# Attention results copied by VectorE, a reordered row-maximum schedule, and the previous batch's projection, statistics and router at other places in the schedule

## The edit

The copy of both types' results moves from ScalarE, where it stood ahead of the last exponential of steps 1 and 5, to VectorE, at the start of steps 1 and 5. VectorE now normalises ahead of the step's maxima instead of behind them, and TensorE transposes the copied result before `times_values` instead of at the step's end. The maxima of a unit are taken in a new order of types and query tiles: one causal tile comes second, and a full cross tile stands in step 6. The maxima's own transpose moves from step 1 to step 0. The projection of the previous batch moves from steps 5 and 7 of unit 0 to steps 3 and 4 of unit 1, its columns and router from unit 2 to unit 3, and its statistics are taken in halves at steps 3 and 7 of unit 1, its rows at steps 3, 4 and 7 of unit 2.

```diff
+        A_ORDER = [(1, 0), (0, 1), (1, 1), (1, 2), (1, 3), (0, 2), (0, 3), (0, 0)]
         def a_unit(k):
-            y, r = (1, k) if k < 8 else (0, k - 8)
-            qt, pair = (r // 2 if y else QT - 1 - r // 2), r % 2
-            return y, qt, pair, (SEQ if y else P * (qt + 1))
-        JOBS = [("max", 0), ("prev", "y"), ("prev", "yt0"), ("prev", "yt1"), ("prev", "z0"), ("y", 0, 1), ("prev", "z1"),
-                ("max", 1), ("y", 0, 0), ("y", 1, 1),
-                ("max", 2), ("y", 1, 0), ("prev", "rt0"), ("prev", "rt1"), ("prev", "logits"), ("y", 2, 1),
-                ("max", 3), ("y", 2, 0), ("y", 3, 1)]
+            y, qt = A_ORDER[k // 2]
+            return y, qt, k % 2, (SEQ if y else P * (qt + 1))
+        JOBS = [("max", 0), ("prev", "y"), ("prev", "yt0"), ("prev", "yt1"), ("y", 0, 1),
+                ("max", 1), ("y", 0, 0), ("prev", "z0"), ("prev", "z1"), ("y", 1, 1),
+                ("max", 2), ("y", 1, 0), ("y", 2, 1),
+                ("max", 3), ("y", 2, 0), ("prev", "rt0"), ("prev", "rt1"), ("y", 3, 1), ("prev", "logits")]
...
-            def exponentials(b, g, v, before_last=None):
+            def exponentials(b, g, v):
-                    if h == G - 1 and before_last:
-                        before_last()
...
-            def copy_o(b, g, y):
-                u = G * b + g
-                act.wait_ge(av_done, AV0 + 8 * u + (4 if y else 8))
-                if isinstance(u, int) and (u, y) == (0, 1):
-                    act.wait_ge(split_low, NSPLIT * BATCH)
-                    for r in range(SPLIT_RING):
-                        act.wait_ge(parts_out[r], parts_written(NSPLIT * BATCH, r))
-                if g:
-                    act.wait_ge(misc_ready, MR0 + job(b, "y", g - 1, y) + 1)
-                elif not (isinstance(b, int) and b == 0):
-                    act.wait_ge(misc_ready, MR0 + (job(b - 1, "y", G - 1, 1) if y else job(b, "prev", "y")) + 1)
-                act.copy(osb[:, y], ps[:, O_BANK]).then_inc(o_copied, 1)
...
-                        if v == 1 and g > 0:
-                            exponentials(b, g, v, lambda: copy_o(b, g - 1, 0))
-                        elif v == 1 and not first:
-                            exponentials(b, g, v, lambda: copy_o(b - 1, G - 1, 0))
-                        elif v == 5:
-                            exponentials(b, g, v, lambda: copy_o(b, g, 1))
-                        else:
-                            exponentials(b, g, v)
-                        if v == 1 and not (last and g == G - 1):
+                        exponentials(b, g, v)
+                        if v == 0 and not (last and g == G - 1):
                             high_rows(b, G * b + g + 1, (g + 1) % 2, "max", g)
-                        if not first and v in (3, 4) and g in (0, 2):
+                        if not first and v in (3, 4) and g in (0, 3):
                             columns_out(b, ("yt" if g == 0 else "rt") + str(v - 3))
-                        if not first and (g, v) == (2, 5):
+                        if not first and (g, v) == (3, 7):
                             router_exp(b)
...
-            copy_o(BATCH - 1, G - 1, 0)
...
+            def copy_o(b, g, y):
+                u = G * b + g
+                dve.wait_ge(av_done, AV0 + 8 * u + (4 if y else 8))
+                if isinstance(u, int) and (u, y) == (0, 1):
+                    dve.wait_ge(split_low, NSPLIT * BATCH)
+                    for r in range(SPLIT_RING):
+                        dve.wait_ge(parts_out[r], parts_written(NSPLIT * BATCH, r))
+                if g:
+                    dve.wait_ge(misc_ready, MR0 + job(b, "y", g - 1, y) + 1)
+                elif not (isinstance(b, int) and b == 0):
+                    dve.wait_ge(misc_ready, MR0 + (job(b - 1, "y", G - 1, 1) if y else job(b, "prev", "y")) + 1)
+                dve.tensor_copy(osb[:, y], ps[:, O_BANK]).then_inc(o_copied, 1)
...
-            def second_stats(b):
-                dve.wait_ge(misc_free, MISC0 + job(b, "prev", "z1") + 1)
+            def second_stats(b, half):
+                dve.wait_ge(misc_free, MISC0 + job(b, "prev", f"z{half}") + 1)
                 dve.sem_inc(dve_waited, 1)
-                for t in range(QT):
+                for t in range(2 * half, 2 * half + 2):
...
-            def second_rows(b, half):
+            def second_rows(b, tiles):
                 dve.wait_ge(v_staged, G * b)
                 dve.wait_ge(rstd2_step, 2 * b)
-                for t in range(2 * half, 2 * half + 2):
+                for t in tiles:
...
-                            unit_max(G * b + g + 2, g % 2, 2 * v)
-                            unit_max(G * b + g + 2, g % 2, 2 * v + 1)
-                        if v == 1 and not (last and g == G - 1):
-                            middle_rows(G * b + g + 1, (g + 1) % 2)
                         if v == 2 and g > 0:
                             normalize(G * b + g - 1, 0, job(b, "y", g - 1, 0))
                         elif v == 2 and not first:
                             normalize(G * b - 1, 0, job(b, "prev", "y"))
+                        if v == 1 and (g or not first):
+                            copy_o(b if g else b - 1, (g - 1) % G, 0)
+                        if v == 5:
+                            copy_o(b, g, 1)
                         if v == 6:
                             normalize(G * b + g, 1, job(b, "y", g, 1))
-                        if not first and g == 0 and v in (5, 7):
-                            residual(b, (v - 5) // 2)
-                        if not first and (g, v) == (1, 3):
-                            second_stats(b)
-                        if not first and g == 2 and v < 2:
-                            second_rows(b, v)
+                        if not first and g == 1 and v in (3, 4):
+                            residual(b, v - 3)
+                        if not (last and g >= 2):
+                            unit_max(G * b + g + 2, g % 2, 2 * v)
+                            unit_max(G * b + g + 2, g % 2, 2 * v + 1)
+                        if v == 0 and not (last and g == G - 1):
+                            middle_rows(G * b + g + 1, (g + 1) % 2)
+                        if not first and g == 1 and v in (3, 7):
+                            second_stats(b, v // 7)
+                        if not first and g == 2 and v in (3, 4, 7):
+                            second_rows(b, {3: (0,), 4: (1,), 7: (2, 3)}[v])
...
+                        if v == 2 and g > 0:
+                            o_to_rows(G * b + g - 1, 0, job(b, "y", g - 1, 0))
+                        elif v == 2 and not first:
+                            o_to_rows(G * b - 1, 0, job(b, "prev", "y"))
+                        if v == 6:
+                            o_to_rows(G * b + g, 1, job(b, "y", g, 1))
                         if v >= 2:
                             times_values(b, g, v - 2)
                         elif g > 0:
@@ -1356,27 +1358,21 @@
                         if not (last and g >= 2):
                             score_unit(G * b + g + 2, ahead_b, ahead_g, 2 * v, (0,))
                         key_scores(b, g, v, 3)
+                        if v == 0 and not (last and g == G - 1):
+                            max_to_rows(G * b + g + 1, (g + 1) % 2, job(b, "max", g))
+                        if not first and g == 0:
+                            if v in (3, 4):
+                                y_to_columns(b, v - 3)
+                        if not first and g == 1 and v in (3, 4):
+                            project_out(b, v - 3)
+                        if not first and g == 3:
+                            if v in (3, 4):
+                                normed_to_columns(b, v - 3)
+                            if v == 7:
+                                router(b)
                         if not (last and g >= 2):
                             score_unit(G * b + g + 2, ahead_b, ahead_g, 2 * v, (1,))
                             score_unit(G * b + g + 2, ahead_b, ahead_g, 2 * v + 1, (0,))
-                        if v == 1 and not (last and g == G - 1):
-                            max_to_rows(G * b + g + 1, (g + 1) % 2, job(b, "max", g))
-                        if v == 2 and g > 0:
-                            o_to_rows(G * b + g - 1, 0, job(b, "y", g - 1, 0))
-                        elif v == 2 and not first:
-                            o_to_rows(G * b - 1, 0, job(b, "prev", "y"))
-                        if v == 6:
-                            o_to_rows(G * b + g, 1, job(b, "y", g, 1))
-                        if not first and g == 0:
-                            if v in (3, 4):
-                                y_to_columns(b, v - 3)
-                            if v in (5, 7):
-                                project_out(b, (v - 5) // 2)
-                        if not first and g == 2:
-                            if v in (3, 4):
-                                normed_to_columns(b, v - 3)
-                            if v == 5:
```

(17 more changed lines are left out.)

## What the kernel has to compute

```python
q, k, v = heads(ln(x) @ Wq + bq), heads(ln(x) @ Wk + bk), heads(ln(x) @ Wv + bv)
y  = softmax(where(causal, q @ k.T * scale, -inf)) @ v          # type 0
y += softmax(qc @ kc.T * scale) @ vc                            # type 1, keys from ctx
x = x + tanh(g_xattn) * (rows(y) @ Wp + bp)
shared = silu(ln(x) @ Ws1) * (ln(x) @ Ws3) @ Ws2
routed = sum over top-2 of sigmoid(ln(x) @ Wg): gate * (silu(ln(x) @ We1) * (ln(x) @ We3)) @ We2
x = x + tanh(g_ffn) * (shared + routed) / 3
```

## Baseline

| | |
|---|---|
| median of three runs | 805.94 us |
| profiled execution: its time, its span | 803.69 us, 802.0 us |
| TensorE busy over the span | 769.9 us (96%) |
| VectorE busy | 425.1 us (53%) |
| ScalarE busy | 393.4 us (49%) |
| GpSimd busy | 236.8 us (30%) |
| mean granted TensorE clock | 0.995 of full speed |

### Profiler output for the unedited kernel

How to read it: one execution, slowest core, us unless ns; L and a number is a source line. 1 busy time by engine, 2 the same in 40 slices (tenths; PEclk the granted TensorE clock), 3 DMA queues, 4 the chain that set the end, 5 groups by cost and what they waited for, 6 DMA issues and landing times.

```text
span 802.0 us, 12357 instructions
## 1 busy us (share of the span) xinstructions
PE 769.9 (96%) x4039; PEld 395.7 (49%) x4040; DVE 425.1 (53%) x638; ACT 393.4 (49%) x831; POOL 236.8 (30%) x277
## 2 busy tenths in 40 slices
PE   8999989999999999999999999999999999999993
PEld 4555433433533435343443345557556666666662
DVE  3568887777688776878767026633222222222220
ACT  2553377777577676667767841110233333333331
POOL 3874442211121211312103220572122232322222
PEclk9999999999999999999999999999999999999997
DMA  5895672233434222344300053694123222232321
GB/s 165 268 259 167 187 215 76 76 86 91 107 101 100 63 80 68 102 101 101 82 28 2 9 188 127 193 323 136 26 47 46 46 42 45 45 46 46 46 39 20
DMA packets 60191, 80.06 MB, mean 100 GB/s; under 512 B 8816, under 2 KB 47472, under 8 KB 60144
## 3 DMA queue, kind: packets, MB, share of 16 engines
q1 hardware_dynamic: 52560, 69.58, 31.4%
q0 software_dynamic: 7152, 9.34, 7.2%
q10 hardware_dynamic: 432, 0.53, 0.2%
HBM read 49.86 MB, written 29.56 MB: 99 GB/s over the span
## 4 chain that ended last, share of the span: by engine, by line
PE 81%; DVE 12%; issue 3%; ACT 2%; POOL 1%; DMA 0%; DVEq 0%; POOLq 0%; ACTq 0%
PE ps L1411 17%; PE ps L1273 11%; PE ps L1257 10%; DVE maxes L764 9%; PE ps L1425 8%; PE ps L1238 7%; PE ps L1436 7%; PE ps L1212 4%; PE ps L1445 3%; PE ps L1418 2%; PE ps L1311 2%; PE ps L1287 2%; PE ps L1241 1%; PE ps L1400 1%; ACT arena L587 1%
## 5 line engine op out<-in xcount | busy, mean ns | idle before, releaser
L764 DVE TENSOR_REDUCE maxes<-ps 128x2 f32<-128x1024 f32 (+3 forms) x256 | 252.6, 1021 | 76.6 <-PE ps L1241 40.5
L587 ACT ACTIVATE arena<-ps 128x512 f32<-128x512 f32 (+3 forms) x512 | 239.7, 519 | 94.2 <-PE ps L1257 90.8
L1257 PE MATMUL ps<-arena 98*128 98x512 bf16 (+3 forms) x512 | 168.7, 343 | 4.2 <-ACT arena L587 3.4
L1238 PE MATMUL ps<-arena 96*128 96x512 bf16 (+3 forms) x512 | 156.2, 340 | 6.8 <-DVE maxes L764 6.6
L1411 PE MATMUL ps<-arena 128*128 x312 | 147.2, 595 | 0.1
L1273 PE MATMUL ps<-arena 128*32 128x512 f32 (+3 forms) x1024 | 115.9, 524 | 2.6 <-issue 1.2
L1257 PEld LDWEIGHTS ps<-arena 98*128 98x128 bf16 x512 | 48.5, 97 | 139.7 <-ACT arena L587 122.2
L1142 POOL DMA_INDIRECT out<-arena x39 | 60.6, 1553 | 184.0 <-ACT arena L683 180.9
L927 DVE SCALAR_TENSOR_TENSOR arena<-arena,ps 128x512 f32<-128x512 f32 x39 | 26.8, 687 | 139.0 <-ACT arena L672 139.0
L1088 POOL TENSOR_SCALAR_AFFINE_SELECT arena<-arena 128x512 f32<-128x512 f32 x64 | 40.7, 637 | 134.8 <-ACT arena L587 134.4
L1411 PEld LDWEIGHTS ps<-arena 128*128 128x128 f32 x312 | 55.6, 190 | 42.0 <-issue 40.5
(11 more groups left out here) (146 smaller groups left out, 746.1 us busy)
## 6 DMA issues: line engine op xcount, KB each, us to landing
stacks<-arena SPq DMA_DIRECT2D x32, 384.0 KB, 3.0
arena<-stacks SPq DMA_DIRECT2D x64, 192.0 KB, 3.5
arena<-in_We SPq DMA_DIRECT2D x24, 512.0 KB, 8.4
arena<-stacks SPq DMA_DIRECT2D x64, 128.0 KB, 3.5
arena<-routed_rows SPq DMA_DIRECT2D x39, 129.0 KB, 2.1
arena<-stacks SPq DMA_DIRECT2D x64, 64.0 KB, 3.6
routed_rows<-pad SPq DMA_DIRECT2D x9, 387.0 KB, 4.4
out<-arena SPq DMA_DIRECT2D x16, 128.0 KB, 2.6
```

The lines of the kernel that those rows point to most:

```text
L587: act.activation(prob[:, v % 4, h, q0:SEQ], ps[:, b_bank(b, g, h)[0], q0:SEQ], ACT.Exp, scale=SCALE).then_inc(exp_done, 1)
L764: dve.tensor_reduce(maxes[:, r, y, 2 * pair:2 * pair + 2, qt], ps[:, slot:slot + 2, 0:keys], AX, ALU.max).then_inc(a_maxed, 1)
L1238: mm = pe.matmul(ps[:, slot + s, 0:keys], stk[0:ROWS, g, 2 * y, h, P * qt:P * qt + P], stk[0:ROWS, g, 2 * y + 1, h, 0:keys], start=True, s ...
L1257: pe.matmul(ps[:, bank, q0:SEQ], stk[0:STACKED, g, 2 * y + 1, h, P * j:P * j + P], stk[0:STACKED, g, 2 * y, h, q0:SEQ], start=True, stop=T ...
```

## Forecast, written ahead of the run

TensorE was taken to set the attention stage's pace, with short stalls on ScalarE or VectorE. Gains of 0.5 and 0.3 us less 0.4 to 0.5 left about 0.35 us in 14 units, 5 us: 801 us, range 791 to 812.

## Timing with the edit

Run time stayed within half a per cent, up by 0.42%.

The changed kernel took 808.36 us (median of 18 runs, 807.58 to 812.23) beside 805.70 us for the kernel before (median of 18 runs, 803.52 to 808.57): a ratio of 1.0042, 95% interval 1.0028 to 1.0056, so slower by about 3 us. The profiled execution took 808.57 us with a span of 806.8 us, 4.8 us more than the span of the profiled execution before (802.0 us).

What follows compares the result with a forecast made beforehand.

Steps and rivals of the forecast that it cites:

- Step 5: Removing the 0.58 us copy ahead of ScalarE's last exponential should give back TensorE's stall of 0.5 us.
- Steps 1 and 2: Removing step 1's copy from ScalarE and making its maxima smaller should give back 0.3 us of TensorE's stall.
- The stall in step 7: TensorE waits for a slot behind step 6's two full maxima, late copy and normalisation; 0.4 to 0.5 us off the gain.
- The previous batch's work: Work moved from one unit to another costs TensorE the same and should change under 1 us.
- The way to the other side: VectorE becomes what TensorE waits for in steps 6 to 1, losing 1 us against 0.8 gained; about 812 us; slower: 0.26.

## Review

### Why the prediction was wrong

The prediction was 801 us with a gain of 0.35 us in each of 14 units; the kernel took 808.36 us, 0.4% slower than before (1.0042, 1.0028 to 1.0056), and a plain attention unit grew from 22.00 to 22.70 us.

The main cause is the new order of maxima, which costs 0.79 us a unit. It puts the causal tile with 512 keys into step 6 of a unit, where the small steps follow. VectorE takes that tile's two maxima in 2.37 us, and in step 7 TensorE has too little other work before it needs the second one's slot. With the old order alone put back, the changed kernel took 798.22 us, 10 us less, and its unit 21.91 us; with nothing changed but these two maxima halved in length, it took 798.63 us, and the interval from step 7 to step 0 fell from 2.70 to 2.11 us. The second cause is that steps 0 to 3, where a gain was forecast, lost 0.28 us.

The steps of the prediction, one by one:

- Step 5, a gain of 0.5 us by taking the copy from ahead of ScalarE's last exponential: right in kind and nearly in size. With the copies alone back on ScalarE, the interval from step 5 to 6 rose from 2.98 to 3.45 us. From the kernel before to the changed one with the old order, steps 5 to 0 together fell by 0.38 us (7.68 to 7.30).
- Steps 1 and 2, a gain of 0.3 us: wrong in sign, and a failed step. Steps 0 to 3 took 8.75 us instead of 8.47. The prediction counted on step 1's smaller tile, but what TensorE waits for there are step 0's two full maxima, which the order leaves as they were; these steps took 8.75 us with the old order too. The copy, now behind those maxima on the same engine and ahead of the transposes that TensorE waits for, costs 0.14 us against the one on ScalarE. Of the other 0.14 us, 0.08 lies between steps 0 and 1 (2.53 for 2.45 us), into which the change moved the maxima's own transpose; its cause wasn't tested.
- The stall in step 7, put at 0.4 to 0.5 us: the right place and mechanism, sized too small, and the dearest part of the loss: with the old order put back the unit gained 0.09 us (22.00 to 21.91). The order costs 0.79 us a unit: 0.60 us of waiting for the two maxima, and 0.19 us that fits TensorE's own work, which left steps where it was partly covered and came to one where it isn't. The prediction priced the wait alone and blamed the late copy and normalisation too. With the copies on ScalarE the wait stayed the same (2.71 us), and VectorE had finished the normalisation and stood idle for 0.41 us before the first of the two maxima, so neither has a part in it. The transposes' earlier place has: put behind step 6's tile again, they brought the interval down to 2.27 us. In the kernel before, with its late transposes, the new order alone cost 0.44 us a unit (812.84 us), and not 0.79.
- The sum: a gain of 0.35 us a unit was forecast and a loss of 0.70 us measured. Of the 1.05 us between them, 0.58 lies in steps 0 to 3, about 0.34 in the order's cost, and 0.12 in the gain of steps 5 to 0.
- The previous batch's work, put at under 1 us: too small, and it hid the loss. 14 units at 0.70 us make 9.8 us, but the medians differ by 2.7 us and the profiled spans by 4.8. The two middle batches grew by 1.45 us each (95.70 to 97.15) where four plain units would give 2.8, and the last batch's third unit, which has no maxima beside it, fell from 17.90 to 15.27 us. In part the moved work covers the wait of step 7 and isn't cheaper itself: where the router stands in that interval, it takes 3.66 us with the new order and with the old one. Moved alone in the kernel before, this work brought nothing (812.63 us): the router then waits for the late normalisation at the seam between batches, and TensorE's clock falls behind it. That this is the late normalisation's doing is borne out in the changed kernel, where putting step 6's transposes and normalisation late brought the same wait back; the kernel before with the moved work and an early normalisation wasn't run.
- The way to the other side, VectorE as the engine waited for from step 6 to step 1 and 812 us: this one came true in its mechanism, with a smaller loss (3 us and not 6).

### What to carry to other kernels

Where one engine fills slots that another empties, ask of each piece what work lies between it and the next use of its slot, not how busy the emptying engine is: VectorE was busy for 18.12 of 22.70 us, and still two pieces in one place cost 0.60 us a unit. A light piece pays only in a step whose wait it ends, and a heavy one belongs where the filling engine has most else to do. A change with several parts is best taken apart when it comes out near zero: here one line cost 10 us, and the rest was worth 7 to 8.

### What the runs showed of the hardware

A short wait can cost far more than itself. With step 6's transposes late, TensorE was busy for 1.43 and 1.68 us of the two stretches of 2 us from 288 us on; then its granted clock stood at 0.50 from 292 to 298 us, which is the level of 1.2 GHz, and the 16 small router products took 2.76 us, against 1.74 us in the changed kernel. The steps from 7 to 1 took 6.28 and 4.20 us at this seam between two batches, against 4.77 and 2.53 us at the next seam of the same execution. The Trainium skill (TensorE: Matmul & The Clock Gate, section "A second HAM failure mode: psum-queue depth-cycling") tells of a kernel whose short idles between groups of matmuls were enough to lower the clock; the trace agrees in kind. But the wait alone doesn't decide it: at that next seam TensorE was busy for only 1.12 us of the 2 us from 388 us on, and its clock stayed at 1.00.

Such falls also come in one execution of a kernel and not in another, and so make spread. Where the projections end, at 108 to 118 us, the granted clock fell to between 0.50 and 0.55 in the lowest stretch of 2 us in four of the eight profiled executions (the two maxima halved, the copies on ScalarE, and both kernels made from the one before) and stayed at 1.00 in the others. The kernel with the halved maxima shows the price:

```profile
110.00:112.00 2.00, 1.95 (x10) 0.88 (x14) 1.54 (x3) 0.95 (x3) 0.00 (x0) 0.50 1.05 221
112.00:114.00 2.00, 2.00 (x10) 0.21 (x3) 0.03 (x1) 0.36 (x1) 0.00 (x0) 0.50 1.03 205
```

This execution took 802.86 us at a mean clock of 0.990, its four others 798.5 to 799.8 us at 0.994. The same is likely, but not shown by a trace, where the mean clock alone differs: with the old order put back, three executions took 797.9 to 798.2 us at 0.994 to 0.995 and two took 800.5 and 800.9 us at 0.993. So a difference of a few us between two kernels' times is read from the lengths of their steps, as above, and not from the times alone.
